# Order of the score products and of the probability transposes in a decoder layer's attention

### What does this kernel compute?

```python
q = apply_rope(rmsnorm((x @ Wq + bq).heads(), qn_w), pos)
lk = apply_rope(rmsnorm((x @ Wlk + blk).heads(), kn_w), pos)
lv = (x @ Wlv + blv).heads()
cs = q @ ck.T * scale            # 4 compressed entries of each sequence, masked
sink_s = q @ sink_k * scale      # one sink of each head
attn = softmax(concat([cs, sink_s]))
lattn = softmax(where(lmask, q @ lk.T * scale, -1e9))
ctx_c = attn[..., :C] @ cv + attn[..., C:] * sink_v
ctx_l = lattn @ lv
out = (0.5 * (ctx_c + ctx_l)).merge_heads() @ Wo + bo
x = layernorm(x + out)
```

### What was edited?

In the program of TensorE, inside a turn, the block that does the scores (step s-2) now stands ahead of the block that transposes the probabilities (step s-3). The instructions, their waits and their signals are the same; the programs of the other engines are not touched.

```diff
@@ -649,18 +649,6 @@
                                              stop=True).then_inc(o_ready, 1)
-                    if has(s0, g, 3):
-
-                        wait(pe, probs, s - 2)
-                        wait(pe, pT_copied, s - 3)
-                        if g == 3:
-                            wait(pe, pcT_copied, t)
-                        for j in range(0, G, 2):
-                            last = nc.tensor.transpose(bank_p[:, j * S:j * S + P], p_loc[:, j * S:j * S + P], ident[:, :])
-                        last.then_inc(p_turned, 1)
-                        if g == 2:
-
-                            nc.tensor.transpose(bank_p[0:PC + NH, 256:256 + P], p_comp, ident[:, :]).then_inc(pc_turned, 1)
                     if has(s0, g, 2):
 
                         wait(pe, s_shifted, s - 2)
@@ -674,6 +662,18 @@
                         nc.tensor.matmul(bank_s[:, 0:G * NK], mem["identb"][:, :], mem["maskb"][:, :],
                                          start=False, stop=True).then_inc(scored, 1)
+                    if has(s0, g, 3):
+
+                        wait(pe, probs, s - 2)
+                        wait(pe, pT_copied, s - 3)
+                        if g == 3:
+                            wait(pe, pcT_copied, t)
+                        for j in range(0, G, 2):
+                            last = nc.tensor.transpose(bank_p[:, j * S:j * S + P], p_loc[:, j * S:j * S + P], ident[:, :])
+                        last.then_inc(p_turned, 1)
+                        if g == 2:
+
+                            nc.tensor.transpose(bank_p[0:PC + NH, 256:256 + P], p_comp, ident[:, :]).then_inc(pc_turned, 1)
                     if has(s0, g, 0):
```

### What did one profiled run look like?

How to read it: one execution, slowest core, us unless ns; L and a number is a source line. 1 busy time by engine, 2 the same in 40 slices (tenths; PEclk the granted TensorE clock), 3 DMA queues, 4 the chain that set the end, 5 groups by cost and what they waited for, 6 DMA issues and landing times. The chain is left out here.

```text
span 1035.9 us, 17922 instructions
## 1 busy us (share of the span) xinstructions
PE 873.1 (84%) x5526; PEld 709.6 (69%) x5526; DVE 698.1 (67%) x1544; ACT 456.0 (44%) x1007; POOL 598.2 (58%) x753
## 2 busy tenths in 40 slices
PE   0759999999999999999999999696878988999600
PEld 0437888888888888888888888584556767777400
DVE  4867788888888878888888888355345554333243
ACT  2314555554555555555545555354254333444302
POOL 2647877888787788778778878243044330000174
PEclk9888999999999999999999999899888789999855
DMA  8351011101101110110110031170011112322133
GB/s 307 162 174 51 25 33 56 51 5 56 56 3 53 56 51 5 56 54 2 56 56 28 28 132 37 54 225 1 1 41 41 41 49 69 93 93 92 59 120 111
DMA packets 57999, 69.41 MB, mean 67 GB/s; under 512 B 6071, under 2 KB 52711, under 8 KB 57063
## 3 DMA queue, kind: packets, MB, share of 16 engines
q1 hardware_dynamic: 51734, 59.10, 17.3%
q0 software_dynamic: 3136, 8.40, 2.6%
q10 hardware_dynamic: 3088, 1.40, 0.5%
HBM read 37.57 MB, written 31.33 MB: 67 GB/s over the span
## 5 line engine op out<-in xcount | busy, mean ns | idle before, releaser
L614 PE MATMUL psum<-w_split,x_parts 128*128 128x512 f32 x1152 | 301.8, 407 | 4.7 <-PEq L190 4.4
L614 PEld LDWEIGHTS psum<-w_split,x_parts 128*128 128x128 f32 x1152 | 211.1, 192 | 45.8 <-issue 4.6
L866 POOL TENSOR_TENSOR arena<-arena,rot_s 128x256 f32<-128x256 f32 x128 | 156.7, 1244 | 71.3 <-issue 38.7
L742 ACT ACTIVATE arena<-arena 128x1024 f32<-128x1024 f32 x64 | 67.8, 1060 | 132.7 <-DVE arena L826 132.7
L877 POOL TENSOR_TENSOR stats<-stats 128x8 f32<-128x8 f32 x64 | 123.0, 1922 | 5.0
L881 POOL TENSOR_TENSOR arena<-arena,stats 128x1024 f32<-128x1024 f32 x64 | 122.3, 1911 | 5.0
L642 PE MATMUL psum<-wo,arena 128*128 128x256 f32 x512 | 122.9, 383 | 1.4 <-ACT arena L737 1.4
L1946 POOL DMA_INDIRECT arena<-routed_rows,rot_s x32 | 30.5, 952 | 139.2 <-DMA routed_rows<-arena 130.1
L642 PEld LDWEIGHTS psum<-wo,arena 128*128 128x128 f32 x512 | 93.2, 192 | 12.1 <-ACT arena L737 1.8
L722 ACT ACTIVATE arena<-psum 64x128 f32<-64x128 f32 x256 | 69.4, 271 | 69.8 <-PE psum L659 67.4
L831 DVE TENSOR_TENSOR arena<-arena,rot_c 128x1024 f32<-128x1024 f32 x64 | 78.4, 1224 | 8.5
(11 more groups left out here) (268 smaller groups left out, 1682.7 us busy)
## 6 DMA issues: line engine op xcount, KB each, us to landing
routed_rows<-wds_raw SPq DMA_DIRECT2D x17, 1024.0 KB, 4.8
arena<-routed_rows SPq DMA_DIRECT2D x39, 128.0 KB, 2.0
routed_rows<-arena SPq DMA_DIRECT2D x39, 128.0 KB, 1.7
x<-in_x SPq DMA_DIRECT2D x1, 2048.0 KB, 7.8
arena<-in_Wq SPq DMA_DIRECT2D x1, 2048.0 KB, 16.1
wo<-in_Wo SPq DMA_DIRECT2D x1, 2048.0 KB, 24.1
arena<-in_Wlk SPq DMA_DIRECT2D x1, 2048.0 KB, 28.9
qk_bias<-in_Wlv SPq DMA_DIRECT2D x1, 2048.0 KB, 15.2
```

The costliest lines, as they stand in the source:

```text
L614: last = nc.tensor.matmul(bank[:, :], xs[:, k, :], w_split[:, i, part, k, g * GW:(g + 1) * GW], start=n == 0, stop=n == 5)
L742: nc.scalar.activation(squares, qk_b, ACT.Square).then_inc(squared, 1)
L866: last = nc.gpsimd.tensor_tensor(halves(part[:, i]), halves(src[:, i, :, 0:ROT])[:, :, ::-1, :], mem["rot_s"][:, i, :].rearrange("p (a b) ...
```

### How long did it take before?

| what | value |
|---|---|
| median of 3 runs | 1036.09 us |
| profiled execution, own time | 1037.77 us |
| its span in the trace | 1035.9 us |
| mean granted TensorE clock | 0.934 |
| TensorE busy (PE) in the span | 873.1 us, 84% |
| VectorE, GpSimd, ScalarE busy | 698.1, 598.2, 456.0 us |
| stretch 350 to 600 us (attention): PE busy | 247.89 us of 250 |
| the same stretch: VectorE, GpSimd, ScalarE busy | 211.39, 201.04, 131.34 us |
| the same stretch: granted clock | 1.00 |

### What was expected?

The prediction took TensorE to bound the attention, so that only its waits could move the time. It summed 0.35 + 0.25 = 0.6 us per tile, over 16 tiles 9 us, to 1045 us, range 1037.5 to 1052.

### Faster or slower?

Slower: a run takes 0.74% more time than it did.

| | before | after |
|---|---|---|
| median of 5 runs | 1036.09 us (1034.56 to 1038.02) | 1044.58 us (1041.76 to 1045.43) |
| profiled execution, own time | 1037.77 us | 1042.81 us |
| its span in the trace | 1035.9 us | 1040.9 us |
| one tile of four turns in the steady part | 36.67 us | 37.04 us |

The ratio after to before is 1.0074, 95% interval 1.0054 to 1.0094: 7.7 us slower (0.0074 × 1036.09), between 5.6 and 9.7 us; the medians alone differ by 8.5 us. The two profiled executions differ by 5.0 us only. One of the reasons is in the last output projection: 3.60 us before at a mean granted clock of 0.74 (665 to 672 us), 2.00 us after at 1.00. Another is that the attention began earlier in the trace after: its first transposes of q start at 75.06 us, at 77.67 us before. From these to the start of the last output projection it is 593.17 us after and 586.05 us before, 7.1 us more.

A forecast was written before the change was run, and what follows sets the result against it.

The forecast's parts named there:

- TensorE bounds the attention: Attention, 350 to 600 us: TensorE busy 247.89 of 250 us at full granted clock; time can only move by its waits.
- the transposes leave that wait: Turn g = 1: scores start no earlier, probability transposes follow them instead of filling the 0.30 us wait; about 0.35 us per tile.
- The product with v loses cover and stalls: Product with v: 1.68 us remain for copies of 1.70 us plus release; stall about 0.1 us most turns, perhaps 0.25 per tile.
- The turn ahead of g = 1 absorbs its own stall: Turn before g = 1: its stall in the product with v is absorbed by the wait in g = 1.
- VectorE gets its scores earlier, but the q projection ends that lead: Three turns of four: scores and VectorE's maxima 0.3 to 0.6 us earlier; waiting for the q projection ends most of it.
- The strongest way to the other side: After a tile's end VectorE catches up, k's copy in g = 1 comes sooner, 0.30 us wait goes; 5 us back, 1031 us.
- the sum: Whole attention: 0.35 + 0.25 = 0.6 us per tile, over 16 tiles 9 us, giving 1045 us.
- The range: Kernel time 1037.5 to 1052 us: the stalls on the copies may vanish or double.

### Why the prediction came close, and where a step missed

The change made the kernel 0.74% slower, 7.7 us (5.6 to 9.7); 9 us had been forecast. **The main cause:** TensorE is full in the attention, and the new order took work out of one wait and created another. Per tile of four turns, the transposes that used to run while the scores waited cost 0.22 us, and the product with v, which now waits for the copied probabilities, costs 0.30 us; a gap that closed in another turn gives 0.15 us back. With the new order in the turn g = 1 alone, the kernel took 1041.39 us (ratio 1.0058); with it in the other three turns, 1037.62 us (1.0016). The steady tile grew by 0.37 us (36.67 to 37.04), the sum of these three.

- **TensorE bounds the attention, and the change only moves waits.** This held. The change moves no work, and the waits and gaps below add up to the growth of the tile.
- **In the turn g = 1 the scores wait for the copy of k anyway, and the transposes leave that wait, 0.35 us per tile.** The mechanism was right, the size too large: 0.22 us (9.12 to 9.34 us when two of the four copies of the probabilities are left out in both orders, so that the product with v waits in neither). The wait itself says the same: with the new order in the turn g = 1 alone the scores waited 0.52 us, where they waited 0.30 us with the transposes ahead of them. The forecast took the transposes at about their recorded length, 0.38 us, but they overlap their neighbours: the distance from the scores' start to the q projection's rose from 0.67 to 0.90 us only.
- **The product with v loses cover and stalls, 0.25 us per tile.** Measured 0.30 us: the tile goes from 37.04 to 36.74 us when two of the four copies are left out, and stays at 36.67 us in the old order. The size came out about right partly by luck. The forecast let the cover shrink by 0.67 us, from 2.35 to 1.68 us; but with two copies left out, where the weight load waits for nothing, it starts 1.48 us behind the transposes in the turn g = 2, 0.87 us less. So the loads wait 0.28 us in each of 49 turns, not 0.1 us; but they used to run 0.23 us ahead of their matmuls, and a turn loses 0.1 to 0.2 us. The release from copy to load, which the forecast put at 0.1 us without a row, measured 0.06 us.
- **The turn ahead of g = 1 absorbs its own stall.** This held: that turn grew from 8.75 to 8.92 us, and where the turn g = 1 kept the old order, the two together stayed (17.86 and 17.84 us).
- **VectorE gets its scores earlier, but the q projection ends that lead.** This held: VectorE's waits for the q projection, 37 in a stretch of 49 turns, rose from 12.6 to 19.6 us.
- **The strongest way to the other side: VectorE catches up, and the wait in g = 1 goes.** It did not happen. VectorE works without a gap for 9.02 us before and 9.01 us after at the tile's border, and the scores of g = 1 come 13.2 us behind the preceding k projection's bias in both orders. Scores that are ready sooner do not shorten a chain that is not waiting for them.
- **What the sum left out.** In the turn g = 3 the new order saves 0.15 us (9.96 to 9.81 us with two copies left out), which the forecast did not have; the rows are in the last section. And it multiplied a steady tile by 16 (0.6 × 16 is 9.6 us, which the forecast wrote as 9), while the ends of the attention behave differently. From the first tile's end to the last steady one are 14 tiles, 14 × 0.37 = 5.2 us. Ahead of them, from the first transposes of q to the first end of a tile, 48.2 us replace 47.2. About 0.3 us of this lies in the first turn (9.42 and 9.10 us), which has no transposes of the probabilities yet, so the order did not make it; in the next one, where the scores wait 1.5 us for the copy of k, 8.88 us replace 8.59. Behind them there is no q projection any more to hide the copies, 0.8 us. So the total came close partly by luck, because two misses offset each other: a steady sum of 0.6 us per tile, of which 0.37 were measured, and ends that were not in it.
- **The range.** It was given as stalls on the copies that vanish or double. By the forecast's own terms that is 0.35 to 0.85 us per tile, 1041.7 to 1049.7 us; the range of 1037.5 to 1052 us was wider than its reason.

The drain is the end of the attention, where turns run without projections. Its second such turn before:

```profile
654.83 0.38 PE L659 MATMUL psum<-ident,arena 128*128 128x128 f32 x2
655.14 0.70 PE L672 MATMUL psum<-arena 128*64 128x69 f32 x16
...
656.42 1.16 PE L688 MATMUL psum<-arena 128*128 128x128 f32 x8 [0.35 <-ACT arena L722]
658.29 1.99 PE L642 MATMUL psum<-wo,arena 128*128 128x256 f32 x8 [0.72 <-ACT arena L737]
```

After (L660 are the scores, L672 the transposes):

```profile
658.61 0.70 PE L660 MATMUL psum<-arena 128*64 128x69 f32 x16
...
659.37 0.38 PE L672 MATMUL psum<-ident,arena 128*128 128x128 f32 x2
...
660.96 1.16 PE L688 MATMUL psum<-arena 128*128 128x128 f32 x8 [1.21 <-ACT arena L722]
662.80 1.99 PE L642 MATMUL psum<-wo,arena 128*128 128x256 f32 x8 [0.69 <-ACT arena L737]
```

From the transposes to the product with v it is 1.59 us in both, and what stands ahead of the transposes is added whole: 2.35 us from the scores to the product with v, against 1.59 us from the transposes in the old order. The turn ahead of it takes 7.13 us in both orders: there the transposes of q behind it wait for GpSimd, and the stall is absorbed. The three parts together, 5.2 + 1.0 + 0.8 = 7.0 us (6.7 us without the first turn), lie inside the measured interval.

### What carries over to other kernels?

On a full engine, order the independent blocks by what follows them: first the block whose result another engine must still handle before this engine goes on, last the block whose result is needed late. A block that stands ahead of a wait is free up to the length of the wait (here the transposes filled 0.22 us of 0.52); before moving it, read what sets the arrival it waits for, and whether that moves too. An absorbed stall, as in the turn ahead of the wait, costs nothing, so price turns by the chain between two waits and not one by one.

### What did the runs show of the hardware?

**The gap ahead of a block depends on the block and on what ran before it.** These are the weight loads in the turn g = 3, before:

```profile
272.16 0.20 PEld L659 LDWEIGHTS psum<-ident,arena 128*128 128x128 f32 x2 [0.33 <-issue]
...
272.53 0.56 PEld L672 LDWEIGHTS psum<-arena 128*64 128x64 f32 x16 [0.17 <-issue]
```

After, where L660 is the scores and L672 the transposes:

```profile
272.10 0.56 PEld L660 LDWEIGHTS psum<-arena 128*64 128x64 f32 x16 [0.33 <-issue]
...
272.75 0.26 PEld L672 LDWEIGHTS psum<-ident,arena 128*128 128x128 f32 x2
```

The first block pays 0.33 us in either order here. The scores behind two short transposes paid another 0.17 us, the transposes behind the scores pay nothing. That is about the 0.15 us that this turn gained. In the turn g = 0 nothing was gained: behind the output projection the transposes' loads show no gap and the scores' loads 0.33 us, and with two copies left out the turn takes 8.74 us in the old order and 8.75 in the new. What the gap consists of, the four waits of the scores or something else, was not isolated.

**VectorE can be held by GpSimd.** The product of the exponentials and their reciprocal sums (L815) takes 0.43 us at the median after, and 1.80 us in the turn g = 0 of a steady tile. The timeline of that turn, kernel after:

```profile
284.62 1.90 POOL L881 TENSOR_TENSOR arena<-arena,stats 128x1024 f32<-128x1024 f32 x1
...
284.99 1.80 DVE L815 TENSOR_TENSOR arena<-arena,stats 128x256 f32<-128x256 f32 x1
```

It began 0.37 us into GpSimd's multiplication and ended 0.27 us behind its end (286.79 and 286.52). It is no single case: in the trace before, 32 of the 64 such products begin inside this multiplication, and each ends 0.27 to 0.29 us behind it, whether it took 0.65 or 1.80 us; the other 32 take 0.42 to 0.44 us. The Trainium skill, "SBUF — State Buffer", section "SBUF: two separate sides", says that a VectorE operation with two SBUF inputs and a GpSimd operation that reads SBUF exclude each other on a port pair for a whole instruction; the trace agrees. In the turn g = 0 these 1.4 us lie inside the chain that sets the wait of the scores in the turn g = 1; no run moved them, so what they cost is not shown.
